# Phase steps shared with GpSimd and cosine arguments as magnitudes, in the tokenizer tables of a vision tower kernel on Trainium2

## The chip, the cores and the metric

One core of a Trainium2 chip runs the whole kernel. The metric is the device time of one execution in microseconds (us); the time of a version is the median of its runs. The engines are TensorE (PE in the profile, PEld for its weight loads), VectorE (DVE), ScalarE (ACT), GpSimd (POOL) and SyncE (SP, whose queue issues most DMAs).

## What is computed

The model makes tokens with a state-space kernel and then runs a gated scan, a mixture of experts, gated linear attention and a second mixture of experts over them. The change touches the tokens alone:

```python
dt = jnp.exp(log_dt)
dt_Lambda = ...                       # dt * Lambda, complex, (128 heads, 64 states)
P = dt_Lambda[..., None] * t          # t = 0 .. 511
P = P - P_max[..., None]
S = jnp.exp(P)
Wc = Wc * num * recip
K = jnp.einsum('chn,hnl->chl', Wc, S).real.astype(jnp.float32)
```

The exponential of a complex number is a decay (an `exp`) times a cosine and a sine of a phase.

## The kernel before, in words

`tokenizer` doesn't make S for 512 values of t. It writes t as a sum of three digits (`STEPS`: 8, 16 and 4 values) and makes a table for each digit: 28 values for 64 heads on each half of the partitions, `ROW` = 1792 columns on 128 partitions. Products of the tables then give S, TensorE contracts it with the weights in eight chunks of 16 heads, and the tokens go to HBM and come back in the layout that the scan layer wants. All later layers depend on these tokens.

The order of the table stage is written out by hand, one function per engine, joined by semaphores:

- `vector` makes the products of phase and digit in two parts, `m` and `kl` (six instructions at L311), and then the phase steps on all 1792 columns: L313 adds the parts, and `sine_args` (L300 to L303) rounds the sum to whole turns, subtracts both parts from it and clamps the result to half a turn. `cosine_args` (L316) makes a second argument, a quarter turn off. Each of these steps waits for the one before it (`c.link`). Then come the same steps for a small table of 256 columns, and two multiplications of sine and cosine by the decay `ke` (L332). L334 negates a part of the sine table and raises `tabr`.
- `scalar` makes the decay with 28 Exps (L417), and then the sine (L421) and the cosine (L422) of the large table, and those of the small one. A table load stands between Exp and Sin.
- `sync` waits for `tabr` and spreads the tables over the partitions by DMA (L187).
- `gpsimd` has nothing to do until the tables have landed; then it makes products of tables for each chunk (L408, L411).

`dch` counts the steps of `vector`, `sines` those of `scalar`, and `br` those of `gpsimd`; `tensor` waits for `br` before each chunk.

Of the kernel before, what the change touches and what calls it, by code (L numbers as in the profile page):

```python
# [11 lines left out]
ALU = mybir.AluOpType  # L12
ACT = mybir.ActivationFunctionType
# [25 lines left out]
MAGIC = 1.5 * 2.0 ** 23  # L39
# [36 lines left out]
def bc(ap, dim, n):  # L76

    shape = list(ap.shape)
    shape[dim] = n
    return ap.to_broadcast(shape)  # L80
# [22 lines left out]
def tokenizer(nc, sem, sb, ps, d, h0, hb, h_in, t_in, stored):  # L103
# [4 lines left out]
    ROW = NK * HH  # L108
# [3 lines left out]
    def group(x, g):  # L112
        at, n = SPANS[g]
        return x[:, at * HH:(at + n) * HH].rearrange("p (h k) -> p h k", k=n)
# [20 lines left out]
    m, kl, mk, ke = (args[:, n * ROW:(n + 1) * ROW] for n in range(4))  # L135
    im, re, spare = powers[:, 0], powers[:, 1], powers[:, 2]
# [7 lines left out]
    by = args[:, 0:2 * HC * TJ].rearrange("p (u h j) -> p u h j", u=2, j=TJ)  # L144
    ob = args[:, 2 * HC * TJ:3 * HC * TJ].rearrange("p (u n) -> p u n", u=2)
    POOL_HEADS = 4
    assert a.at <= TOK_WORDS
    LO, HI = slice(0, NS), slice(NS, P)
    INV = 1.0 / TWO_PI
# [12 lines left out]
    dch = sem("tok_vector_chain")  # L162
    ker = sem("tok_decay_args")
    arg, sines = sem("tok_sine_args"), sem("tok_sines")
    tabr = sem("tok_tables_ready")
    apr, br = sem("tok_factors_in_psum"), sem("tok_b_by_gpsimd")
    ur = sem("tok_u_then_b_by_vector")
    prod, evac = sem("tok_products"), sem("tok_evacuated")

# [12 lines left out]
    def sync(sp):  # L182
        def spread(to, half, src, k):

            frm = LO if k < 2 else HI
            cols = slice(2 * HC * (k % 2), 2 * HC * (k % 2) + 2 * HC)
            sp.dma_start(to[half, :, 2 * HC * k:2 * HC * (k + 1), :], src[frm, :, cols, :]).then_inc(t_in[k], 16)  # L187

        def pair(first, g):
            at, n = SPANS[g]  # L190
            return powers[:, first:first + 2, at * HH:(at + n) * HH].rearrange("p t (h k) -> p t h k", k=n)

        def tables(k):
            spread(low_tab, LO, pair(0, 0), k)
            spread(low_tab, HI, pair(0, 0), k)
            spread(high_tab, LO, pair(1, 1), k)
            spread(high_tab, HI, pair(0, 1), k)

        def factors(k):
            if k:  # L200
                spread(fac_tab, LO, coeffs[:, 0:2], k)
            spread(fac_tab, HI, coeffs[:, 1:3], k)

        h0v = h0.rearrange("h (c i) j -> (c i) h j", i=TI)

        def rows_at(k):
            return slice(k, NH, NHC)

        def rows_of(heads, b0, b1):

            return h0[heads].rearrange("h (c i) j -> h c (i j)", i=TI)[:, b0:b1]

        def store(k, b):
            sp.wait_ge(evac, 2 * k + b + 1)
            for x, half in enumerate((LO, HI)):
                first = k * HC + b * H8 + x * H4
                sp.dma_start(h0v[:, first:first + H4, :],
                             ob[half, k % 2, b * QC:(b + 1) * QC].rearrange("p (h j) -> p h j", j=TJ)).then_inc(stored[k % 2], 16)

        def load_chunk(k):  # L220

            sp.wait_ge(stored[k % 2], 16 * 4 * (k // 2 + 1))
            sp.dma_start(hb[rows_at(k), 0:NB, :], rows_of(slice(k * HC, (k + 1) * HC), 0, NB)).then_inc(h_in[0], 16)

        sp.wait_ge(tabr, 1)
        tables(0)
        sp.wait_ge(tabr, 2)
        sp.wait_ge(t_in[0], 4 * 16)
        factors(0)
        sp.wait_ge(tabr, 3)  # L230
        for k in range(1, 3):
            tables(k)
            factors(k)
        last = NHC - 1
        for k in range(NHC):
            store(k, 0)
            if k >= 2:
                load_chunk(k - 2)
            store(k, 1)
            if k == 0:  # L240
                tables(3)
                factors(3)
        load_chunk(last - 1)
        sp.wait_ge(stored[last % 2], 2 * 16 * NHC)
        heads = slice(last * HC, NH)
        for g in range(NQ):
            sp.dma_start(hb[rows_at(last), 4 * g:4 * g + 4, :], rows_of(heads, 4 * g, 4 * g + 4)).then_inc(h_in[g], 16)

    def vector(v):
# [55 lines left out]
        def spread(x, w):  # L305
            return bc(x.unsqueeze(2), 2, w)

        v.wait_ge(ker, 1)
        for to, x in ((m, fhi), (kl, flo)):
            for g, (at, n) in enumerate(SPANS):  # L310
                c.put(v.tensor_tensor(group(to, g), bc(kt[:, at:at + n].unsqueeze(1), 1, HH), spread(x, n), ALU.mult))  # L311
        c.wait()
        c.link(v.tensor_tensor(mk, m, kl, ALU.add))  # L313
        def cosine_args(out, x):

            return v.scalar_tensor_tensor(out=out, in0=x, scalar=0.25, in1=x, op0=ALU.is_gt, op1=ALU.subtract)  # L316

        c.put(v.memset(quarter, float(np.float32(np.pi / 2))))
        sine_args(im, m, mk, kl)
        cosine_args(re, im).then_inc(arg, 1)  # L320

        k4 = bc(kt2.unsqueeze(1), 1, HH)
        ms, ks, mks, co, si = sm
# [1 line left out]
        c.link(v.tensor_tensor(ks, k4, spread(flo, 4), ALU.mult))  # L325
        c.link(v.tensor_tensor(mks, ms, ks, ALU.add))
        sine_args(si, ms, mks, ks)
        cosine_args(co, si).then_inc(arg, 1)

        for n, t in enumerate((im, re)):  # L330
            v.wait_ge(sines, n + 2)
            c.put(v.tensor_tensor(t, t, ke, ALU.mult))  # L332
        c.wait()
        v.tensor_scalar(ni2, group(im, 1), -1.0, None, ALU.mult).then_inc(tabr, 1)  # L334

# [39 lines left out]
        for k in range(NHC):  # L375
            u = k % 2
            hh = slice(k * HC, (k + 1) * HC)
            fac, i1 = in_psum(u)
            U4 = ub[:, u].rearrange("p h (c i) -> p h c i", i=TI)
            v.wait_ge(apr, k + 1)  # L380
            if k >= 2:
                v.wait_ge(prod, 2 * (k - 1))
            c.put(v.tensor_tensor(U4, bc(wre[:, hh, :].unsqueeze(3), 3, TI), bc(fac[:, 0].unsqueeze(2), 2, NB), ALU.mult))
            for b in range(2):
                h8 = slice(k * HC + b * H8, k * HC + (b + 1) * H8)
                o8 = slice(b * H8, (b + 1) * H8)
                part = ps[:, 4 + b, :].rearrange("p (h c i) -> p h c i", i=TI, c=NB)
                if k:
                    v.wait_ge(ur, 4 * (k - 1) + 2 * b + 1)
                c.link(v.tensor_tensor(part, bc(wim[:, h8, :].unsqueeze(3), 3, TI), bc(fac[:, 1, o8].unsqueeze(2), 2, NB), ALU.mult))  # L390
                v.tensor_tensor(U4[:, o8], U4[:, o8], part, ALU.add).then_inc(ur, 1)
                mine = slice(b * H8 or POOL_HEADS, (b + 1) * H8)
                here = slice(k * HC + mine.start, k * HC + mine.stop)
                small, big = outer(i1[:, mine], D2[:, here])
                v.tensor_tensor(by[:, u, mine].rearrange("p h (b c) -> p h b c", c=SMALL), small, big, ALU.mult).then_inc(ur, 1)  # L395

    def gpsimd(g):
        for k in range(NHC):
            u = k % 2
            hh = slice(k * HC, (k + 1) * HC)  # L400
            if u == 0:
                if k == 0:
                    g.wait_ge(tabr, 3)
                g.wait_ge(t_in[k // 2], 6 * 16 if k else 4 * 16)
            if k >= 2:
                g.wait_ge(prod, 2 * (k - 1))
            small, big = outer(R1[:, hh], D1[:, hh])
            g.tensor_tensor(bx[:, u].rearrange("p h (b c) -> p h b c", c=SMALL), small, big, ALU.mult).then_inc(br, 1)  # L408
            hh = slice(k * HC, k * HC + POOL_HEADS)
            small, big = outer(I1[:, hh], D2[:, hh])  # L410
            g.tensor_tensor(by[:, u, 0:POOL_HEADS].rearrange("p h (b c) -> p h b c", c=SMALL), small, big, ALU.mult).then_inc(br, 1)  # L411

    def scalar(s):
# [4 lines left out]
        ins.then_inc(sines, 1)  # L418
        for n, (sine, cosine) in enumerate(((im, re), (sm[4], sm[3]))):
            s.wait_ge(arg, n + 1)  # L420
            s.activation(sine, sine, ACT.Sin, scale=-TWO_PI).then_inc(sines, 1)  # L421
            s.activation(cosine, cosine, ACT.Sin, bias=quarter, scale=-TWO_PI).then_inc(sines, 1)  # L422

        def factors(k):
# [26 lines left out]
    def tensor(t):  # L451
        for k in range(NHC):
            u = k % 2
            t.wait_ge(br, 2 * k + 2)
            for b in range(2):
                t.wait_ge(ur, 4 * k + 2 * b + 2)
                if k >= 2:
                    t.wait_ge(evac, 2 * (k - 2) + b + 1)
                for h in range(H4):
                    for n, rhs in enumerate((bx, by)):  # L460
                        for x, half in enumerate((LO, HI)):
                            hh = H8 * b + H4 * x + h
                            mm = t.matmul(ps[half, 2 * u + b, h * TJ:(h + 1) * TJ], ub[:, u, hh, :], rhs[:, u, hh, :], start=(n == 0), stop=(n == 1))  # L463
                mm.then_inc(prod, 1)
# [2061 lines left out]
```

## Time and profile before

| | |
|---|---|
| median of 3 runs | 1501.57 us (1500.65 to 1503.5) |
| the profiled execution | 1504.54 us, span of its trace 1502.8 us |
| busy share of the span | PE 89%, DVE 54%, POOL 32%, ACT 26% |
| from the last phase product to the first table DMA | 17.04 to 35.30 us, POOL idle |
| first matmul | 53.93 us |
| granted TensorE clock, mean | 0.965 |

The profile is one execution, and its times are microseconds from the start of the span. A row of the timeline gives start, duration, engine, line, operation, what it writes and reads, and, in brackets, how long the engine had been idle before it and what ended that. All the arrays of the table stage lie in one tensor, `sb`, so that "sb<-sb" is an instruction with all its operands in SBUF, and "sb<-sb,ps" is one with an operand in PSUM. The chain of waits follows the work that ended last back from the end of the kernel.

### The profile page before, as it was taken

How to read it: one execution, taken by the hardware profiler on the slowest of the kernel's cores; microseconds unless marked ns; L12 is line 12 of the kernel's file. 1: busy time of each engine (PE TensorE's matmuls, PEld its weight loads, DVE VectorE, ACT ScalarE, POOL GpSimd, SP SyncE). 2: the span in 40 equal slices, each digit the busy share in tenths (PEclk: the TensorE clock that was granted, in tenths of full speed). 3: DMA queues.
4: the chain of work that ended last, by engine and by line, in shares of the span. 5: the costliest groups of instructions: out<-in, count | busy, mean ns of one | idle time of the engine just before them, and what ended most of it. 6: DMA issues, size and time to landing. Idle time of an engine off the chain costs nothing.

```text
span 1502.8 us, 22388 instructions
## 1 busy us (share of the span) xinstructions
PE 1338.1 (89%) x6727; PEld 1040.0 (69%) x6728; DVE 815.6 (54%) x1685; ACT 387.2 (26%) x764; POOL 473.5 (32%) x343
## 2 busy tenths in 40 slices
PE   0458759999999999499998899999999989999997
PEld 0445348887444444257775788888888879999996
DVE  8976987554222222845668755555555543333332
ACT  3125052211111111333234222333323212222221
POOL 0635320541444443001211057332333223333332
PEclk9988979999999999689999999999999999999999
DMA  4670026005955554400003215656666589777433
GB/s 96 141 182 0 1 95 223 23 16 192 347 89 91 91 90 58 139 23 0 1 1 109 103 51 185 228 199 212 208 207 206 215 311 356 192 199 192 76 70 43
DMA packets 80468, 197.66 MB, mean 132 GB/s; under 512 B 12128, under 2 KB 23264, under 8 KB 76896
## 3 DMA queue, kind: packets, MB, share of 16 engines
q1 hardware_dynamic: 60304, 154.79, 30.3%
q0 software_dynamic: 20096, 42.02, 15.3%
q8 instruction: 35, 0.57, 0.2%
q14 instruction: 33, 0.27, 0.1%
HBM read 112.24 MB, written 81.02 MB: 129 GB/s over the span
## 4 chain that ended last, share of the span: by engine, by line
PE 77%; DVE 13%; issue 4%; ACT 2%; DMA 2%; POOLq 1%; POOL 0%; SPq 0%; DVEq 0%; ACTq 0%
PE ps L1657 25%; PE ps L1724 19%; PE ps L1786 9%; PE ps L2223 6%; PE ps L1812 5%; PE ps L1754 2%; PE ps L576 2%; PE ps L1800 1%; PE ps L2192 1%; DVE held L516 1%; PE ps L817 1%; PE ps L882 1%; PE ps L883 1%; PE ps L1668 1%; DVE held L1412 1%
## 5 line engine op out<-in xcount | busy, mean ns | idle before, releaser
L1724 PE MATMUL ps<-moe_rounded 128*128 128x384 f32 (+2 forms) x1800 | 374.8, 350 | 0.0
L1724 PEld LDWEIGHTS ps<-moe_rounded 128*128 128x128 f32 x1800 | 326.3, 188 | 33.3
L1412 DVE SCALAR_TENSOR_TENSOR held<-ps,moe_scratch,held 128x512 f32<-128x512 f32 (+1 forms) x255 | 187.6, 747 | 181.0 <-PE ps L1657 180.9
L1657 PE MATMUL ps<-moe_expert_parts,moe_rows_parts 128*128 (+1 forms) x1320 | 256.3, 347 | 2.6 <-DVE moe_rows_parts L1436 1.5
L1657 PEld LDWEIGHTS ps<-moe_expert_parts,moe_rows_parts 128*128 128x128 f32 (+1 forms) x1320 | 217.5, 188 | 15.6 <-issue 3.3
L1657 PE MATMUL ps<-moe_rounded 128*128 128x512 f32 (+1 forms) x765 | 216.8, 399 | 11.2 <-DVE moe_rounded L1394 10.9
L1422 DVE TENSOR_TENSOR moe_scratch<-moe_scratch,ps 128x256 f32<-128x256 f32 (+1 forms) x80 | 37.7, 472 | 235.5 <-ACT moe_scratch L1639 235.5
L1657 PEld LDWEIGHTS ps<-moe_rounded 128*128 128x128 f32 (+1 forms) x765 | 137.6, 184 | 36.8 <-DVE moe_rounded L1394 12.3
L1786 PE MATMUL ps<-moe_experts,moe_scratch 128*128 x320 | 144.1, 593 | 0.6 <-issue 0.6
L1517 POOL TENSOR_TENSOR moe_split_parts<-moe_scratch,moe_split_parts 128x704 fp32r<-128x704 f32 (+2 forms) x48 | 88.7, 1854 | 173.3 <-ACT moe_split_parts L1621 173.3
L1501 POOL DMA_INDIRECT slot_tokens<-moe_scratch x68 | 73.7, 1083 | 165.3 <-DVE held L1412 158.6
L1639 ACT ACTIVATE moe_scratch<-ps 128x256 f32<-128x256 f32 (+1 forms) x80 | 34.0, 425 | 332.0 <-PE ps L1786 193.0
L1608 ACT ACTIVATE moe_scratch<-ps 128x384 f32<-128x384 f32 (+2 forms) x75 | 38.7, 516 | 306.8 <-PE ps L1724 306.8
L1786 PEld LDWEIGHTS ps<-moe_experts,moe_scratch 128*128 128x128 f32 x320 | 57.7, 190 | 58.8 <-issue 58.8
L2223 PE MATMUL ps<-gla_rounded 128*128 128x512 f32 x384 | 96.0, 407 | 1.9 <-ACT moe_scratch L2139 1.9
L463 PE MATMUL ps<-sb 128*64 128x128 f32 x512 | 33.5, 290 | 63.4 <-DVE sb L395 56.2
L2223 PEld LDWEIGHTS ps<-gla_rounded 128*128 128x128 f32 x384 | 73.6, 195 | 18.4 <-issue 3.0
L576 PE MATMUL ps<-held,moe_xn 128*128 128x128 f32 (+1 forms) x268 | 40.0, 295 | 48.3 <-DVE moe_xn L565 41.5
L1812 PE MATMUL ps<-moe_experts,moe_scratch 128*128 x160 | 75.4, 593 | 1.1 <-DVE moe_scratch L1444 1.1
L576 PEld LDWEIGHTS ps<-held,moe_xn 128*128 128x128 f32 (+1 forms) x268 | 33.7, 154 | 61.6 <-issue 33.3
L463 PEld LDWEIGHTS ps<-sb 128*64 128x64 f32 x512 | 30.5, 146 | 65.8 <-POOL sb L411 56.6
L1534 POOL DMA_INDIRECT held<-xn_rows,moe_scratch x40 | 39.3, 983 | 94.7 <-PE ps L1754 53.8
(327 smaller groups left out, 1666.8 us busy)
## 6 DMA issues: line engine op xcount, KB each, us to landing
moe_expert_parts<-expert_parts SPq DMA_DIRECT2D x8, 3840.0 KB, 13.3
expert_parts<-moe_split_parts SPq DMA_DIRECT2D x32, 704.0 KB, 3.7
moe_scratch<-in_ffn_gate_up SPq DMA_DIRECT2D x32, 352.0 KB, 5.0
xn_rows<-moe_xn SPq DMA_DIRECT2D x2, 4096.0 KB, 13.3
moe_experts<-in_ffn_gate_up SPq DMA_DIRECT2D x8, 1024.0 KB, 11.0
expert_parts<-moe_split_parts SPq DMA_DIRECT2D x8, 1024.0 KB, 4.6
moe_scratch<-in_ffn_sh_gate_up SPq DMA_DIRECT2D x15, 512.0 KB, 3.4
tokens<-sb SPq DMA_DIRECT2D x32, 128.0 KB, 3.1
```

Of the source, the lines that this page charges most:

```text
L463: mm = t.matmul(ps[half, 2 * u + b, h * TJ:(h + 1) * TJ], ub[:, u, hh, :], rhs[:, u, hh, :], start=(n == 0), stop=(n == 1))
L576: ins = t_eng.transpose(ps_bank[:, k * r:(k + 1) * r], xn[0:r, t, k * P:(k + 1) * P], ident[0:r, 0:r])
L1412: v.scalar_tensor_tensor(out=hb[0:rows, t, :], in0=ps[0:rows, ADDED[t % 3], :], scalar=sg[0:rows, t:t + 1], in1=hb[0:rows, t, :], op0=ALU. ...
L1501: p.indirect_dma_start(out=slots, out_offset=bass.IndirectOffsetOnAxis(ap=pos_u[0:r, j, t:t + 1], axis=0), in_=tab_u[0:r, t, j, :], in_off ...
L1517: p.tensor_tensor(part[0:rows, x, 1, 0:w], raw[0:rows, x, 0:w], part[0:rows, x, 0, 0:w], ALU.subtract).then_inc(plr, 1)
L1534: p.indirect_dma_start(out=xg_of[t % DEEP], out_offset=None, in_=xd, in_offset=bass.IndirectOffsetOnAxis(ap=idx_u[:, t, 0:1], axis=0)).the ...
L1608: s.activation(unit_sil(u, m), unit_banks(u, m)[0], ACT.Silu).then_inc(silr, 1)
L1657: mm = t.matmul(out, lhs(k, x), rhs(k, y), start=(k == 0 and i == 0), stop=(k == ks - 1 and i == 2))
L1724: mm = t.matmul(unit_banks(u, m)[j], weights(k, x, j), xT[y][:, k, unit_cols(m)], start=(k == 0 and i == 0), stop=(k == KD - 1 and i == 2))
L1786: mm = t.matmul(ps[:, u, 0:2 * F], xgT[:, u, k], exg(e, k, 0, 2 * F), start=(k == 0), stop=(k == KD - 1))
L1812: mm = t.matmul(ps[:, 6 + u, :], ehT[0:FR[f], u, f, :], exd(e, f, FR[f]), start=(f == 0), stop=(f == NF - 1))
L2223: mm = t.matmul(out[0:r], xT[:, j % 2, x, k, 0:r], w[:, y, k, :], start=(k == 0 and i == 0), stop=(stop and k == KD - 1 and i == 2))
```

## The change

The last 512 of the 1792 columns (`by_pool`) of the five phase steps and of the two multiplications by the decay go to GpSimd; VectorE keeps 1280 (`by_vector`). The cosine argument is no longer made on VectorE: ScalarE takes the magnitude of the clamped phase (`Abs`) into the cosine's place, in the large table and in the small one. `br` now counts GpSimd's seven new steps first, and `vector`, `scalar` and `sync` wait for it.

```diff
+    CUT = ROW - 512
+    B0 = 7
+    by_vector, by_pool = slice(0, CUT), slice(CUT, ROW)
...
         sp.wait_ge(tabr, 1)
+        sp.wait_ge(br, B0)
         tables(0)
...
+        products_at.append(c.n)
         c.wait()
-        c.link(v.tensor_tensor(mk, m, kl, ALU.add))
-        def cosine_args(out, x):
-
-            return v.scalar_tensor_tensor(out=out, in0=x, scalar=0.25, in1=x, op0=ALU.is_gt, op1=ALU.subtract)
-
+        mine = [x[:, by_vector] for x in (im, m, mk, kl)]
+        c.link(v.tensor_tensor(mine[2], mine[1], mine[3], ALU.add))
         c.put(v.memset(quarter, float(np.float32(np.pi / 2))))
-        sine_args(im, m, mk, kl)
-        cosine_args(re, im).then_inc(arg, 1)
+        sine_args(*mine)
+        v.sem_inc(arg, 1)
...
         sine_args(si, ms, mks, ks)
-        cosine_args(co, si).then_inc(arg, 1)
+        v.sem_inc(arg, 1)
 
         for n, t in enumerate((im, re)):
             v.wait_ge(sines, n + 2)
-            c.put(v.tensor_tensor(t, t, ke, ALU.mult))
+            c.put(v.tensor_tensor(t[:, by_vector], t[:, by_vector], ke[:, by_vector], ALU.mult))
+        v.wait_ge(br, B0)
         c.wait()
...
     def gpsimd(g):
+        x, mm, mmk, kk, e = (t[:, by_pool] for t in (im, m, mk, kl, ke))
+        g.wait_ge(dch, products_at[0])
+        g.tensor_tensor(mmk, mm, kk, ALU.add).then_inc(br, 1)
+        g.wait_ge(br, 1)
+        g.tensor_scalar(x, mmk, MAGIC, -MAGIC, ALU.add, ALU.add).then_inc(br, 1)
+        g.wait_ge(br, 2)
+        g.tensor_tensor(x, x, mm, ALU.subtract).then_inc(br, 1)
+        g.wait_ge(br, 3)
+        g.tensor_tensor(x, x, kk, ALU.subtract).then_inc(br, 1)
+        g.wait_ge(br, 4)
+        g.tensor_scalar(x, x, -0.5, 0.5, ALU.max, ALU.min).then_inc(br, 1)
+        for n, t in enumerate((im, re)):
+            g.wait_ge(sines, n + 2)
+            g.tensor_tensor(t[:, by_pool], t[:, by_pool], e, ALU.mult).then_inc(br, 1)
...
             s.wait_ge(arg, n + 1)
+            if n == 0:
+                s.wait_ge(br, 5)
+            s.activation(cosine, sine, ACT.Abs).then_inc(apr, 1)
             s.activation(sine, sine, ACT.Sin, scale=-TWO_PI).then_inc(sines, 1)
+            s.wait_ge(apr, n + 1)
             s.activation(cosine, cosine, ACT.Sin, bias=quarter, scale=-TWO_PI).then_inc(sines, 1)
...
-            t.wait_ge(br, 2 * k + 2)
+            t.wait_ge(br, B0 + 2 * k + 2)
```

The order of instructions on ScalarE, from the Exps to the cosine of the small table; in brackets the semaphores that a row waits for (`tok_sine_args` is `arg`, `tok_b_by_gpsimd` is `br`). Before:

```order
L417 ACTIVATE sb<-sb 128x64 x27
L421 ACT_TABLE_LOAD
L421 ACTIVATE sb<-sb 128x1792 [waits tok_sine_args]
L422 ACTIVATE sb<-sb 128x1792
L421 ACTIVATE sb<-sb 128x256 [waits tok_sine_args]
L422 ACTIVATE sb<-sb 128x256
```

And now, L441 being the magnitude, L442 the sine and L444 the cosine:

```order
L435 ACTIVATE sb<-sb 128x64 x27
L441 ACTIVATE sb<-sb 128x1792 [waits tok_b_by_gpsimd,tok_sine_args]
L442 ACT_TABLE_LOAD
L442 ACTIVATE sb<-sb 128x1792
L444 ACTIVATE sb<-sb 128x1792 [waits tok_magnitudes_then_factors_in_psum]
L441 ACTIVATE sb<-sb 128x256 [waits tok_sine_args]
L442 ACTIVATE sb<-sb 128x256
L444 ACTIVATE sb<-sb 128x256 [waits tok_magnitudes_then_factors_in_psum]
```

The table load moved from ahead of the wait for the arguments to behind it, and behind the magnitude.

GpSimd, from its first instructions to the first product of tables (L426, L408 before), after the change; before it, L767 was followed by the ISA row and that product:

```order
L767 MEMSET sb 128x128
L404 ISA
L404 TENSOR_TENSOR sb<-sb 128x512 [waits tok_vector_chain]
L406 TENSOR_SCALAR sb<-sb 128x512 [waits tok_b_by_gpsimd]
L408 TENSOR_TENSOR sb<-sb 128x512 [waits tok_b_by_gpsimd]
L410 TENSOR_TENSOR sb<-sb 128x512 [waits tok_b_by_gpsimd]
L412 TENSOR_SCALAR sb<-sb 128x512 [waits tok_b_by_gpsimd]
L415 TENSOR_TENSOR sb<-sb 128x512 [waits tok_sines] x2
L426 TENSOR_TENSOR sb<-sb 128x2048 [waits tok_tables_spread0_then_expert_weights_loaded,tok_tables_ready]
```

Seven instructions of 512 columns came in, each behind a semaphore of DVE, of ScalarE or of GpSimd's own step before it.

## Rows read from the trace of the kernel before

**Rows 1.** The chain of waits, 12 to 53 us: start us, us, what.

```profile
17.04 2.02 DVE sb L313
19.11 1.10 DVE sb L300
...
25.48 2.02 DVE sb L316
...
30.25 0.42 DVE sb L316
30.68 3.88 DVE sb L332 x2
34.58 0.69 DVE sb L334
...
47.93 2.01 DMA sb<-sb
```

**Rows 2.** The timeline, 27.3 to 35.5 us, DVE and ACT.

```profile
27.42 0.42 DVE L324 TENSOR_TENSOR sb<-sb 128x256 f32<-128x256 f32 x1
27.53 1.70 ACT L421 ACTIVATE sb<-sb 128x1792 f32<-128x1792 f32 x1 [10.64 <-DVE sb L316]
...
28.67 0.30 DVE L300 TENSOR_SCALAR sb<-sb 128x256 f32<-128x256 f32 x1
29.00 0.43 DVE L301 TENSOR_TENSOR sb<-sb 128x256 f32<-128x256 f32 x1
29.14 1.77 ACT L422 ACTIVATE sb<-sb 128x1792 f32<-128x1792 f32 x1
```

**Rows 3.** Waits of the SP queue, 0 to 60 us: total us, times, longest.

```profile
SPq L187 <- DVE sb L372: 7.2, 1, 7.2
```

**Rows 4.** The timeline, 707.1 to 709.3 us, DVE and POOL, later layer.

```profile
707.18 0.74 DVE L2010 SCALAR_TENSOR_TENSOR held<-moe_xn,held 128x512 f32<-128x512 f32 x1
707.34 1.74 POOL L2072 TENSOR_TENSOR moe_xn<-moe_scratch 128x512 f32<-128x512 f32 x1 [6.83 <-DVE moe_scratch L1999]
...
708.57 1.06 DVE L2010 SCALAR_TENSOR_TENSOR held<-moe_xn,held 128x512 f32<-128x512 f32 x1
```

**Rows 5.** The timeline, 136 to 141 us, DVE and POOL, scan layer.

```profile
136.37 1.89 DVE L675 TENSOR_TENSOR_SCAN sb<-sb 64x516 f32<-64x516 f32 x1
137.13 2.19 POOL L753 TENSOR_TENSOR held<-held,sb 128x512 f32<-128x512 f32 x1
138.29 2.12 DVE L677 TENSOR_TENSOR_SCAN sb<-sb 64x516 f32<-64x516 f32 x1
```

**Rows 6.** The timeline, 699.0 to 700.5 us, DVE and POOL.

```profile
699.22 1.29 POOL L2072 TENSOR_TENSOR moe_xn<-moe_scratch 128x512 f32<-128x512 f32 x1 [6.83 <-DVE moe_scratch L1999]
699.26 1.28 DVE L551 TENSOR_SCALAR held<-held 128x4 int32<-128x4 int32 x1
```

**Rows 7.** The timeline, 48 to 53 us, the first chunk of products.

```profile
48.33 3.71 POOL L408 TENSOR_TENSOR sb<-sb 128x2048 f32<-128x2048 f32 x1 [47.23 <-DVE sb L372]
...
50.25 0.28 ACT L438 ACTIVATE ps<-sb 128x128 f32<-128x128 f32 x1
...
50.63 1.22 DVE L383 TENSOR_TENSOR sb<-sb,ps 128x1024 f32<-128x1024 f32 x1 [2.39 <-ACT ps L438]
```

**Rows 8.** The timeline, 716.4 to 719.6 us, POOL and DVE.

```profile
716.63 2.87 POOL L2072 TENSOR_TENSOR moe_xn<-moe_scratch 128x512 f32<-128x512 f32 x1 [7.55 <-DVE moe_scratch L1999]
...
716.47 1.89 DVE L565 TENSOR_SCALAR moe_xn<-held 16x512 f32<-16x512 f32 x4
```

**Rows 9.** The timeline, 133 to 135 us, ACT: a table load on the way.

```profile
133.57 1.28 ACT L778 ACT_TABLE_LOAD   x1
134.87 0.39 ACT L778 ACTIVATE sb<-ps 128x258 f32<-128x258 f32 x1
```

**Rows 10.** The timeline, 0 to 1 us, POOL: fills.

```profile
0.26 0.10 POOL L2517 MEMSET const-float32-0.0<- 128x1 f32 x1 [0.26 <-issue]
...
0.75 0.20 POOL L744 MEMSET sb<- 128x128 f32 x1 [0.29 <-POOLq L2517]
```

More of the change, by code:

```diff
@@ L146, in tokenizer @@
     POOL_HEADS = 4
+    CUT = ROW - 512
+    B0 = 7
+    by_vector, by_pool = slice(0, CUT), slice(CUT, ROW)
+    products_at = []
     assert a.at <= TOK_WORDS
@@ L165, in tokenizer @@
     tabr = sem("tok_tables_ready")
-    apr, br = sem("tok_factors_in_psum"), sem("tok_b_by_gpsimd")
+    apr, br = sem("tok_magnitudes_then_factors_in_psum"), sem("tok_b_by_gpsimd")
     ur = sem("tok_u_then_b_by_vector")
@@ L379, in vector @@
             U4 = ub[:, u].rearrange("p h (c i) -> p h c i", i=TI)
-            v.wait_ge(apr, k + 1)
+            v.wait_ge(apr, k + 3)
             if k >= 2:
```

## The prediction

> **What bounds the kernel now.** I read the chain of waits first. From 17.04 us to 47.93 us every piece of it but the last is a Vector (DVE) instruction of the table stage, and then it goes over a DMA to the first product [rows 1]. Nothing runs beside it that could end later: ScalarE sat idle for 10.64 us before the first sine [rows 2], GpSimd for 47.23 us before its first product [rows 7], and the SP queue waited 7.2 us for L372 [rows 3]. So the tokens, and through them all that follows, begin when this chain ends, and a microsecond here is a microsecond of the kernel. The timeline shows how the stage is joined: the phase steps on 1792 columns run from 17.04 to 27.50, the sine starts 0.03 later, at 27.53, and the cosine ends at 30.91. DVE is by then in the small steps, which end at 30.67, and the two multiplications by the decay take it to 34.58, when L334 starts and releases the table DMAs [rows 1, 2]. I take the start of that instruction (L338 after the change) as the measure: what is behind it is the same work in the same order. The DMAs that it releases shift with it, and as SP waits 7.2 us for the next table anyway, they stay covered.
>
> **The change, part by part.**
>
> *DVE's share.* Five phase steps and two multiplications shrink from 1792 to 1280 columns. A two-input step is 2.02 us at 1792 columns and 0.43 at 256, so (2.02 - 0.43)/1536 = 1.04 ns a column, and 1.49 us at 1280; a one-input step is 1.10 and 0.30, so 0.83 us [rows 1, 2]. The cosine arguments (2.02 us large, 0.42 small) leave DVE.
>
> *GpSimd's share.* 512 columns: three two-input steps, two one-input steps, two multiplications. A two-input step of 512 columns is 1.29 us when nothing disturbs it [rows 6]. No row has a one-input step on GpSimd. Below, it can't be cheaper than a fill that only writes: 0.10 us for 1 column and 0.20 for 128 give 0.10 + 512 x 0.8 ns = 0.50 us [rows 10]; above, I take the step with two inputs, 1.29. I take the middle, 0.90, as it reads one stream where the one row reads none and the other two. The Trainium skill (GPSIMD Engine Reference, Engine selection) states that one-input elementwise work runs there at roughly line rate; an estimate by that page is 512 columns at 1.2 GHz, 0.43 us, plus a fixed part, which would take about 0.7 us off the sum below. No row here shows it.
>
> *The two don't run side by side.* Here the change and the trace part. Where GpSimd worked beside DVE in the tokenizer, DVE read one operand from PSUM, and both kept their time (3.71 beside 1.22) [rows 7]. In the changed steps every operand is in SBUF. The rows for that case: a DVE step with two SBUF inputs took 1.06 us instead of 0.74 when a GpSimd step was under way, and GpSimd's took 1.74 instead of 1.29 as DVE's was under way [rows 4]. DVE's scans and GpSimd's additions follow each other in the same way, 1.89, 2.19 and 2.12 us interleaved [rows 5]; even a DVE scalar step of 4 columns waited out the whole GpSimd step, 1.28 us [rows 6]. So they take turns. From rows 4: GpSimd's step ends at 707.34 + 1.74 = 709.08 and takes 1.29, so it began at 707.79, 0.13 before DVE's recorded end (707.92). DVE's next ends at 709.63 and takes 0.74, so it began at 708.89, 0.19 before GpSimd's end. In a turn, then, GpSimd adds its duration less 0.13, DVE its duration less 0.19. DVE waits for its own step before each next one, so GpSimd, already waiting, gets in after each, as in rows 5.
>
> *Phase steps.* DVE's first starts at 17.04 as before; GpSimd hears of the last product a little later and queues behind it. Ends: DVE 18.53; then GpSimd +1.16, DVE +0.64, GpSimd +0.77, DVE +1.30, GpSimd +1.16, DVE +1.30, GpSimd +1.16, DVE +0.64, GpSimd +0.77: 27.43. With 0.03 for the hand-over ScalarE starts at 27.46, against 27.53. DVE's saving is eaten by GpSimd's turns.
>
> *ScalarE.* The magnitude of 1792 columns is a new instruction ahead of the sine; I price it as the sine of that shape, 1.70 us (the one with a bias is 1.77, the other end) [rows 2]. The table load stood behind the last Exp, in idle time; now it stands behind the magnitude, on the path: 1.28 us and 0.02 until the next starts [rows 9]. So the sine starts at 27.46 + 1.70 + 1.30 = 30.46 and ends at 32.16; the cosine starts 0.09 before that end, as now, and ends at 33.84. DVE's small steps, 2.83 us without their cosine arguments (27.42 to 30.25 in rows 1, 2), end near 30.1 and stay hidden; they were what the multiplication waited for. If the magnitude weren't there the sine would again wait for them.
>
> *Multiplications.* DVE 32.19 to 33.68, then in turns GpSimd +1.16, DVE +1.30, GpSimd +1.16: 37.30; the second half of each finds the cosine ready. DVE then waits for GpSimd's seventh step, a wait that is new, and SP waits for the same: 0.10 for such a double wait, as L383 started 0.10 after L438 had ended [rows 7], and L338 starts at 37.40 instead of 34.58: **+2.82 us**. Queued behind it on DVE is the whole rest of the chain; GpSimd has nothing else to do until the tables land.
>
> *Edits at no cost.* Renumbered semaphores, and the small magnitude of 256 columns on ScalarE behind the large cosine: DVE needs the last sine only behind the second pass of exp steps, several microseconds later.
>
> **Sum.** +2.8 us. The profiled execution took 1504.54 us, 3.0 over the median of the runs shown (1501.57); added to the median, 1504.4. The unknown price of the one-input step counts twice: +2.0 at 0.50 us, +3.6 at 1.29, so 1503.6 to 1505.2 for this case by itself. 0.2%, about what a measurement of this kernel tells from no change, is 3.0 us: the forecast lies at that edge.
>
> **Rivals.**
> - *No turns (faster).* If plain steps with two SBUF inputs don't keep GpSimd out, DVE ends its five at 23.30 (three of 1.49, two of 0.83, gaps of 0.03), GpSimd at about 23.2, ScalarE starts at 23.33, the sine ends at 28.03, the cosine at 29.71, the second multiplication at 31.23, and L338 starts at 31.3: -3.3 us, 1498.3. It decides from the first step at 17 us on. For it: rows 7 only, with a PSUM operand. Against it: rows 4 to 6. 10%.
> - *Turns in the phase steps only.* Then the second multiplication follows the cosine and L338 starts at 35.45: +0.9, 1502.4. 5%.
> - *DVE keeps its turn.* In one place GpSimd waited out four DVE steps in a row (2.87 us) [rows 8], but these were independent, with no wait between. If that holds here, GpSimd starts its five only at 23.2 and ends at 29.3: +1.8 on top, 1506.2. A longer hand-over would come to the same sum: the Trainium skill (SBUF — State Buffer, A bandwidth-pool intuition that's wrong (but worth ruling out)) has the loser blocked until DVE's end and some 115 ns more, where rows 4 have 0.13 before the end; an estimate by that page is seven turns of GpSimd at 0.25 more each, 1.7 us. 12% together.
>
> **How the numbers follow.** The turns as summed get 73%. Of that a bit over half lies under +3.0 us (a one-input step under about 1 us), the rest above. Within 0.2%: 0.39 + 0.05 = 0.44; slower: 0.34 + 0.12 = 0.46; faster: 0.10. The range leaves out the first rival: its low end is the case of +0.9 less the 0.9 us by which the lowest run shown lies under the median, 1501.5; its high end is the third rival and 0.3, 1506.5.
>
> **What would show it.** In the timeline from 17 us: GpSimd's and DVE's phase steps longer than 1.29 and 1.49 us, ends interleaved, the last near 27.4; a magnitude of 1.70 us, a table load directly behind it, the sine near 30.5; multiplications near 2.5 us each; L338 near 37.4. Steps at 1.29 and 1.49 us side by side would make it wrong, towards 1498; so would a one-input step on GpSimd far from 0.9 us, by twice the difference; or a table load that has left the path, by 1.3 us.

## The result, and the profile after the change

| | before | after |
|---|---|---|
| median of 8 runs each, alternating on one chip | 1502.18 us (1500.65 to 1505.04) | 1507.24 us (1504.91 to 1509.66) |
| ratio after to before | | 1.0029 [1.002, 1.0039] |
| the profiled execution | 1504.54 us, span 1502.8 | 1509.09 us, span 1507.3 |
| granted TensorE clock, mean | 0.965 | 0.965 |
| start of the instruction that releases the tables | 34.58 us (L334) | 38.72 us (L338) |

The change is slower by about 0.3%: the ratio is +4.4 us of 1502.18, and its interval +3.0 to +5.9 us (the two medians differ by 5.06). The measure of the prediction, the start of L338, moved by 4.14 us; 2.82 were forecast. The timeline of the table stage after the change, DVE, POOL and ACT (start us, duration us, engine, line, operation, what it writes and reads, and in brackets the idle time before it and what ended that):

```profile
17.13 1.49 DVE L320 TENSOR_TENSOR sb<-sb 128x1280 f32<-128x1280 f32 x1
17.18 2.56 POOL L404 TENSOR_TENSOR sb<-sb 128x512 f32<-128x512 f32 x1 [16.10 <-DVE sb L316]
18.66 1.76 DVE L305 TENSOR_SCALAR sb<-sb 128x1280 f32<-128x1280 f32 x1
...
19.83 2.39 POOL L406 TENSOR_SCALAR sb<-sb 128x512 f32<-128x512 f32 x1
20.46 1.78 DVE L306 TENSOR_TENSOR sb<-sb 128x1280 f32<-128x1280 f32 x1
22.27 1.49 DVE L307 TENSOR_TENSOR sb<-sb 128x1280 f32<-128x1280 f32 x1
22.30 2.58 POOL L408 TENSOR_TENSOR sb<-sb 128x512 f32<-128x512 f32 x1
23.80 1.77 DVE L308 TENSOR_SCALAR sb<-sb 128x1280 f32<-128x1280 f32 x1
24.96 1.72 POOL L410 TENSOR_TENSOR sb<-sb 128x512 f32<-128x512 f32 x1
25.71 1.25 DVE L327 TENSOR_TENSOR sb<-sb 128x256 f32<-128x256 f32 x1
26.77 1.99 POOL L412 TENSOR_SCALAR sb<-sb 128x512 f32<-128x512 f32 x1
26.89 0.82 DVE L328 TENSOR_TENSOR sb<-sb 128x256 f32<-128x256 f32 x1
27.75 0.43 DVE L329 TENSOR_TENSOR sb<-sb 128x256 f32<-128x256 f32 x1
28.21 0.70 DVE L305 TENSOR_SCALAR sb<-sb 128x256 f32<-128x256 f32 x1
28.86 1.70 ACT L441 ACTIVATE sb<-sb 128x1792 f32<-128x1792 f32 x1 [13.17 <-POOL sb L412]
```

In turns as forecast: GpSimd's add of 512 columns is recorded as 2.56 us, and DVE's rounding of 1280 columns as 1.76. But GpSimd's one-input steps (L406, L412) are recorded as 2.39 and 1.99 us, and the last of them ends at 26.77 + 1.99 = 28.76 us, not at 27.43. The chain of waits from there:

```profile
26.77 2.00 POOL sb L412
28.86 1.70 ACT sb L441
30.57 1.28 ACT L442
31.87 1.71 ACT sb L442
33.65 5.05 POOL sb L415 x2
38.72 0.69 DVE sb L338
...
52.07 2.02 DMA sb<-sb
```

GpSimd's steps, the magnitude, the table load and the sine now follow each other, then GpSimd's two multiplications. The DMA that landed ahead of the first product began at 47.93 [rows 1] and begins now at 52.07: again 4.14. So the loss arises in the table stage. It is carried on from there, but not to the tenth: the span as a whole is 4.5 longer (1507.3 against 1502.8), and the 0.4 between the two isn't accounted for.

### The profile page after: what moved, and what is told of

Its sections match the earlier page's. It is cut to its first block, busy times and chain, and to the rows that moved or that the text cites. A ratio compares the mean times of both kernels' runs of the same rounds, so it can differ in the third digit from the quotient of the medians.

```text
span 1507.3 us, 22400 instructions
## 1 busy us (share of the span) xinstructions
PE 1338.9 (89%) x6727; PEld 1041.8 (69%) x6728; DVE 814.7 (54%) x1683; ACT 388.9 (26%) x766; POOL 488.9 (32%) x350
## 4 chain that ended last, share of the span: by engine, by line
PE 78%; DVE 12%; issue 4%; ACT 2%; DMA 2%; POOL 1%; POOLq 1%; SPq 0%; DVEq 0%; ACTq 0%
PE ps L1679 25%; PE ps L1746 20%; PE ps L1808 9%; PE ps L2245 6%; PE ps L1834 5%; PE ps L1776 2%; PE ps L598 2%; PE ps L1822 1%; PE ps L2214 1%; DVE held L538 1%; PE ps L839 1%; PE ps L904 1%; PE ps L905 1%; PE ps L1690 1%; DVE held L1434 1%
```

## The experiments

The theory: two engines in turns, GpSimd's one-input step at some 1.93 us in place of 0.90, and magnitude and table load on the path as priced. The rivals differ from run to run and stand in the expectations. "Start" is the start of the releasing instruction, 34.58 before and 38.72 with the change. The runs stand in two sets, each with its own runs of the kernel before: 1503.56 us the median in one (first four rows), 1502.58 in the other.

| | start, us | median, us | ratio to before |
|---|---|---|---|
| magnitudes alone | 34.34 | 1502.24 | 0.9993 [0.9984, 1.0002] |
| magnitudes, early load | 32.88 | 1501.22 | 0.9988 [0.9979, 0.9998] |
| sine first | 32.85 | 1499.34 | 0.998 [0.9971, 0.9989] |
| the change, early load | 37.39 | 1507.38 | 1.0019 [1.0008, 1.003] |
| GpSimd alone, then DVE | 43.75 | 1511.86, one run | not timed |
| multiplications on DVE | 37.63 | 1506.6 | 1.0025 [1.0014, 1.0036] |
| 256 columns | 36.08 | 1504.44 | 1.0013 [1.0001, 1.0025] |
| DVE's operands in PSUM | 35.19 | 1503.71 | 1.0001 [0.9989, 1.0014] |

The starts tell the cases apart to a tenth of a microsecond; the times follow them, but two kernels whose starts are within 1.5 us have overlapping intervals.

**GpSimd alone.** What does one of GpSimd's steps cost when nothing disturbs it? DVE waits until GpSimd has done its steps; two further steps that change nothing (a clamp with one operation, a copy) widen the scale.

```diff
+        v.wait_ge(br, 7)
         mine = [x[:, by_vector] for x in (im, m, mk, kl)]
...
+        g.wait_ge(br, 5)
+        g.tensor_scalar(x, x, -0.5, None, ALU.max).then_inc(br, 1)
+        g.wait_ge(br, 6)
+        g.tensor_copy(mmk, x).then_inc(br, 1)
```

> DVE waits with its phase steps until GpSimd has made its own, so GpSimd's prices stand alone; behind its fifth step GpSimd makes two more that change nothing, a clamp with one operation and a copy, 512 columns each. Theory: two-input steps 1.28 us, one-input steps with two operations 1.92. Rival 1 (the one-input step is cheap, some 0.65 us, and was held up by DVE): 0.65. Rival 2 (GpSimd's steps are slow by themselves, no turns): two-input steps 2.5, one-input 2.4. Open: whether one operation costs less than two. DVE's steps then take 1.49 and 0.83 us undisturbed; start near 44 us, 9 to 10 us over the kernel before.

The timeline of POOL:

```profile
17.20 1.25 POOL L405 TENSOR_TENSOR sb<-sb 128x512 f32<-128x512 f32 x1 [16.11 <-DVE sb L316]
18.54 1.94 POOL L407 TENSOR_SCALAR sb<-sb 128x512 f32<-128x512 f32 x1
20.57 1.26 POOL L409 TENSOR_TENSOR sb<-sb 128x512 f32<-128x512 f32 x1
21.91 1.26 POOL L411 TENSOR_TENSOR sb<-sb 128x512 f32<-128x512 f32 x1
23.25 1.93 POOL L413 TENSOR_SCALAR sb<-sb 128x512 f32<-128x512 f32 x1
25.27 1.49 POOL L415 TENSOR_SCALAR sb<-sb 128x512 f32<-128x512 f32 x1
26.82 0.61 POOL L417 COPY sb<-sb 128x512 f32<-128x512 f32 x1
```

A two-input step with one operation takes 1.25 to 1.26 us, a one-input step with two operations 1.93 to 1.94, one with a single operation 1.49, a copy 0.61. So the number of inputs doesn't set the price: the second operation adds 0.44 us, and even the one-input step with a single operation takes longer than the step with two inputs. What makes that form dear no run shows. The Trainium skill (GPSIMD Engine Reference, Engine selection) puts one-input work at roughly line rate; an estimate by it was 0.43 us and a fixed part. The copy comes near that with its 0.61, the steps of this change don't: 1.93 is four and a half times 0.43.

**DVE's operands in PSUM.** Are they turns, that is, does SBUF keep the two apart? DVE's part of `m` and its working array move to PSUM, so that none of its large phase steps has two inputs in SBUF, or its one input and its output there. GpSimd's arrays stay.

```diff
+        flat = ps[:, :, :].rearrange("p b n -> p (b n)")
+        pm, pw = (flat[:, n * CUT:(n + 1) * CUT] for n in range(2))
...
-        sine_args(*mine)
+        c.link(v.tensor_scalar(mine, pw, MAGIC, -MAGIC, ALU.add, ALU.add))
+        c.link(v.tensor_tensor(pw, mine, pm, ALU.subtract))
+        c.link(v.tensor_tensor(pw, pw, low, ALU.subtract))
+        c.link(v.tensor_scalar(mine, pw, -0.5, 0.5, ALU.max, ALU.min))
```

> The change with DVE's phase steps on PSUM: m and the working array of its 1280 columns lie there, so that none of its five large steps has two inputs in SBUF, and its one-input steps read PSUM. GpSimd's share is as in the change. Theory (turns at SBUF): GpSimd's steps take 1.28 and 1.92 us beside DVE's, DVE's about 1.5 each, both end near 25.4, the magnitude starts at 25.5, start at 35.4, +0.8 us on the kernel before although DVE's own steps are longer than in the change. Rival (GpSimd is slow beside any work of DVE): GpSimd ends at 28.8 or later, start near 38.7.

The timeline, DVE and POOL:

```profile
17.18 1.50 DVE L327 TENSOR_TENSOR ps<-ps,sb 128x1280 f32<-128x1280 f32 x1
17.23 1.26 POOL L414 TENSOR_TENSOR sb<-sb 128x512 f32<-128x512 f32 x1 [16.15 <-DVE sb L323]
18.59 1.94 POOL L416 TENSOR_SCALAR sb<-sb 128x512 f32<-128x512 f32 x1
18.73 1.49 DVE L329 TENSOR_SCALAR sb<-ps 128x1280 f32<-128x1280 f32 x1
...
20.25 1.50 DVE L330 TENSOR_TENSOR ps<-sb,ps 128x1280 f32<-128x1280 f32 x1
20.61 1.27 POOL L418 TENSOR_TENSOR sb<-sb 128x512 f32<-128x512 f32 x1
```

Side by side, GpSimd's steps and DVE's two-input steps have the times that they take alone. GpSimd's first step, 2.56 us with the change, is 1.26, and its last ends at 25.23 instead of 28.76. The work is the same and the place of DVE's operands decides: the waits come from both engines' operands in SBUF. It is dear in one point: DVE's one-input step takes 1.49 us from PSUM, where it takes 0.82 from SBUF to SBUF with nothing beside it; here GpSimd was at work beside it, and no run has it from PSUM alone. And it is no gain over leaving GpSimd out: the start of 35.19 is later than the 34.34 of the magnitudes alone, below.

**The multiplications on DVE.** Both multiplications go back to DVE on all 1792 columns; the phase steps stay shared.

```diff
-    B0 = 7
+    B0 = 5
...
-            c.put(v.tensor_tensor(t[:, by_vector], t[:, by_vector], ke[:, by_vector], ALU.mult))
+            c.put(v.tensor_tensor(t, t, ke, ALU.mult))
...
-        for n, t in enumerate((im, re)):
-            g.wait_ge(sines, n + 2)
-            g.tensor_tensor(t[:, by_pool], t[:, by_pool], e, ALU.mult).then_inc(br, 1)
```

> The change with the two multiplications on DVE alone, 1792 columns; GpSimd keeps the phase steps. Theory: sine at 33.56 as in the change, two multiplications of 2.02 us behind it, start at 37.6, 1.1 us less than the change, +3.0 on the kernel before. Rival (no turns in the multiplications, GpSimd's share saves 0.5 us a piece): start at 38.7 or later.

The start is 37.63, 1.09 earlier: GpSimd's part of the multiplications costs what it was meant to save and a microsecond more. The gain can't be told in the times (1.0025 against 1.0029, with intervals that overlap).

**256 columns.** GpSimd's share is halved.

```diff
-    CUT = ROW - 512
+    CUT = ROW - 256
```

> The change with 256 columns for GpSimd. Theory: DVE 1.76 and 0.96 us, GpSimd 0.75 and 1.06 a step; in turns the phase steps end near 26.7, the sine ends at 31.5, start at 36.1, +1.5 us on the kernel before. Rival (GpSimd's price is a fixed cost of each step, not one by column): phase steps end near 28.5, start near 38, +3.5.

The timeline, DVE and POOL:

```profile
18.91 1.35 DVE L305 TENSOR_SCALAR sb<-sb 128x1536 f32<-128x1536 f32 x1
...
19.54 1.67 POOL L406 TENSOR_SCALAR sb<-sb 128x256 f32<-128x256 f32 x1
20.30 1.83 DVE L306 TENSOR_TENSOR sb<-sb 128x1536 f32<-128x1536 f32 x1
...
25.00 1.67 POOL L412 TENSOR_SCALAR sb<-sb 128x256 f32<-128x256 f32 x1
```

The phase steps end at 26.67 (25.00 + 1.67) and the start is 36.08. So the less GpSimd takes, the sooner it ends: 38.72 with 512 columns, 36.08 with 256, and with none:

**Magnitudes alone.** The kernel before, with the cosine arguments as magnitudes on ScalarE and nothing on GpSimd.

```diff
-        cosine_args(re, im).then_inc(arg, 1)
+        v.sem_inc(arg, 1)
...
+            s.activation(cosine, sine, ACT.Abs).then_inc(apr, 1)
             s.activation(sine, sine, ACT.Sin, scale=-TWO_PI).then_inc(sines, 1)
+            s.wait_ge(apr, n + 1)
```

> ScalarE makes the magnitudes, GpSimd makes nothing; DVE keeps all 1792 columns. Theory (the two engines take turns at SBUF, and GpSimd's one-input step takes 1.92 us): without GpSimd the phase steps end at 25.5 us, the magnitude, the load and the sine follow to 30.3, and the instruction that releases the table DMAs (34.58 before, 38.72 in the change) starts at 34.3; the time is within 0.5 us of the kernel before. Rival (what ScalarE got, 3.0 us of magnitude and load, makes most of the +4.1): that start comes near 37.5, and the time is some 3 us over the kernel before.

The chain of waits:

```profile
24.42 1.10 DVE sb L303
25.61 1.70 ACT sb L417
27.32 1.28 ACT L418
28.61 1.71 ACT sb L418
30.34 3.97 DVE sb L328 x2
34.34 0.69 DVE sb L330
```

Magnitude and load cost more than the cosine arguments that leave DVE, so the sine begins 1.08 us later than before (28.61 for 27.53, [rows 2]); but the small steps no longer hold up the multiplications, which begin 0.34 sooner (30.34 for 30.68, [rows 1]). Magnitudes alone are worth -0.24 at this instruction (-0.31 from the start of the stage, which came 0.07 later), and the whole loss is GpSimd's share: 38.72 - 34.34 = 4.38. Of that 28.76 - 25.52 = 3.24 are the phase steps, 1.09 the multiplications (the run above), and 0.05 are left.

**The table load taken off the path**, with the magnitudes alone and with the whole change: a sine of one column behind the last Exp, whose result nothing reads.

```diff
+        ins = s.activation(cr[:, 0:1], dre[:, 0:1], ACT.Sin)
         ins.then_inc(sines, 1)
```

> As e1, with a sine of one column behind the last Exp, so that the table load falls into ScalarE's idle time. Theory: 1.3 us less than e1, start at 33.0, 1.6 us under the kernel before. Rival (a load on the path costs more than its row, or a magnitude needs a load of its own): 34.3 or later.

> The change with the same early load. Theory: the phase steps end at 28.8 as in the change, the sine starts 1.3 us earlier (30.6), start at 37.4, +2.8 us on the kernel before. Rival (the rest of the path, the small steps of DVE or a turn, takes the place of the load): start at 38 or later.

The start comes 1.46 us sooner with the magnitudes alone (34.34 to 32.88) and 1.33 with the change (38.72 to 37.39): the load was on the path, at its full 1.28 or a little more. It doesn't come back ahead of the sine; the magnitude needs none of its own.

**Sine first.** With the load early, ScalarE can begin with the sine: the phases go to a spare array, the sine reads it and writes `im`, and the magnitude comes behind it, beside DVE.

```diff
-        sine_args(im, m, mk, kl)
+        sine_args(spare, m, mk, kl)
...
+            s.activation(sine, x, ACT.Sin, scale=-TWO_PI).then_inc(sines, 1)
+            if n == 0:
+                s.activation(cosine, x, ACT.Abs).then_inc(apr, 1)
```

> As e2, with the phases in a scratch array, so that ScalarE makes the sine first and the magnitude behind it, in DVE's time for the first multiplication. Theory: the sine ends at 27.3, DVE's small steps at 28.4 are the last wait ahead of the first multiplication, the cosine at 30.7 is that ahead of the second, start at 32.8, 1.8 us under the kernel before. Rival (DVE is not what the stage waits for once ScalarE's part is late): no better than e2.

The chain of waits:

```profile
25.65 1.70 ACT sb L420
27.34 1.60 ACT sb L422
28.96 1.80 ACT sb L424
30.79 2.04 DVE sb L328
32.85 0.69 DVE sb L330
```

Sine, magnitude and cosine (L420, L422, L424) now are the path, and the first multiplication is beside the cosine. The start is 32.85, as the theory had it, but the magnitude first gave 32.88, so the rival (no better) holds as well: the order gave nothing more, since the second multiplication waits for the cosine, behind all three. The 1.9 us between the medians of these two (1501.22 and 1499.34) aren't in the starts, and their intervals overlap: no gain of the one over the other is shown. Against the kernel before, 0.998 [0.9971, 0.9989] is faster by 3.0 us (1.7 to 4.4), and it is the one kernel here whose interval lies more than a microsecond below the kernel before. Its start is 1.73 us earlier; the rest of the 3.0 isn't accounted for, though 1.7 is just inside the interval.

## Why the prediction was wrong, point by point

The time lies 2.8 us above the forecast and 0.7 above the range. 1.3 of these are the start of L338 (38.72 for 37.40). The runs of the kernel before that alternated with the change had a median 0.6 higher than the 1501.57 to which the sum was added. The other 0.9 are the difference between the shift in the trace (4.14) and that of the medians (5.06), within the interval of the ratio.

| | forecast, us | measured, us |
|---|---|---|
| DVE's steps on 1280 columns, undisturbed | 1.49, 0.83 | 1.49, 0.82 |
| GpSimd's two-input step, undisturbed | 1.29 | 1.25 to 1.26 |
| GpSimd's one-input step, undisturbed | 0.90 (0.50 to 1.29) | 1.93 to 1.94 |
| end of the phase steps | 27.43 | 28.76 |
| magnitude, table load | 1.70, 1.28 | 1.70, 1.28 |
| sine's start | 30.46 | 31.87 |
| from the sine's end (start + 1.70) to L338 | 5.24 | 5.15 |
| start of L338 | 37.40 | 38.72 |

**The step that failed** is the price of GpSimd's one-input step: "above, I take the step with two inputs, 1.29". That was taken as an upper bound because one stream is less than two. GpSimd alone takes 1.93 to 1.94 for it, half more than the upper end. The rounding adds and subtracts and the clamp takes a maximum and a minimum, two operations on an element, where the two-input step has one; but that is only 0.44 of it, as one operation on one input already takes 1.49. So the middle was wrong, and so were the ends and with them the range: its high end rested on a rival that didn't happen, not on this price.

**It didn't count twice, a second step that missed.** The prediction said that a price far from 0.9 would shift the end by twice the difference: 2 x 1.03 on +2.82 would be +4.9. The measured shift is 4.14, 0.09 of it from the start of the stage. The reason is in the turns. DVE's two-input steps waited only for the first part of GpSimd's one-input step. With the undisturbed durations: L406 ended at 22.22, so it began at 20.29; L306 beside it ended at 22.24 and takes 1.49, so it began at 20.75, 0.46 behind L406's start, and ran beside the rest. L328 and L412 show the same (ends 27.71 and 28.76, undisturbed 0.43 and 1.93: starts 27.28 and 26.83), and L329 then takes its undisturbed 0.43 inside L412. With 256 columns the wait is half as long: DVE's rounding (L305) ended at 20.26, so L406, taking 0.13 off as in rows 4, began at 20.13; L306 ended at 22.13 and takes 1.76 by DVE's first add in that run, so it began at 20.37, 0.24 behind. DVE's one-input step did wait to the end: the small L305 of 0.30 us was recorded as 0.70 and ended at 28.91, so it began at 28.61, 0.15 before L412's end. As L306 was done by the time GpSimd was, L307 followed it at once, and GpSimd, "already waiting" in the forecast, came 0.03 us too late for that turn.

**What held.** The turns: GpSimd's first step ended at 19.74 and takes 1.26, so it began at 18.48, 0.14 before the recorded end of DVE's add (18.62); 0.13 was taken from rows 4. The Trainium skill (SBUF — State Buffer, SBUF: two separate sides) has one side hold the ports for its whole instruction and the other block fully. The trace agrees for steps with two inputs in SBUF and for DVE's one-input steps, but for those 0.14 us at the end; for DVE's two-input steps beside a one-input step of GpSimd it doesn't, as L306 ran for 1.47 us beside L406, and there the measurement decides. What the same page says under Who interferes with whom would go with it: the second input of a DVE step comes through the shared read interface, so that such a step could go on once GpSimd had read its 512 columns. That the wait is 0.46 us for 512 columns and 0.24 for 256 fits; still it is argued, and no run here shows where GpSimd's reading ends. Magnitude, load and multiplications came as priced (the double wait ahead of L338 took 0.03, not 0.10), and the early load and the multiplications on DVE moved the start by what these prices say.

**The rivals.** *No turns*: fell in the phase steps with the change's own timeline; it is what DVE's operands in PSUM bring about, and the end is then 35.19, not 31.3, since the one-input steps cost 1.93 and the multiplications still take turns. *Turns in the phase steps only*: fell, the multiplications are 5.05 us of GpSimd's. *DVE keeps its turn, or a longer hand-over*: GpSimd missed one turn of five, for the reason above, and no hand-over was longer than in rows 4: where the prediction cites 115 ns after DVE's end, GpSimd began 0.13 to 0.15 us before it in the turns of this trace. The rival's sum, +4.6, came nearest the measured one, through another mechanism.

## What to carry to other kernels

- Price an elementwise step on GpSimd by its form and its operations, not by its inputs alone: a two-operation step on one input took 1.5 times the step with two inputs, a one-operation step 1.2 times. Where no row shows the form, the row of another form is no bound.
- Dividing a chain of dependent SBUF steps between VectorE and GpSimd saved nothing where the two took turns: the start came later the more columns were given away (34.34, 36.08 and 38.72 for 0, 256 and 512). VectorE's operands in PSUM ended the turns in the phase steps, but the start (35.19) was still later than without GpSimd; here the best was to leave GpSimd out.
- A function ahead of another table's function on an idle ScalarE can move a table load from idle time onto the path. A one-column use of the function ahead of the wait put it back (1.3 to 1.5 us).

## What was not expected of the hardware

- GpSimd's prices at 128x512 in f32, undisturbed: copy 0.61 us, one input and one operation 1.49, one input and two operations 1.93 to 1.94, two inputs 1.25 to 1.26; 0.06 to 0.09 between steps that depend on each other.
- A one-input step of GpSimd let DVE's two-input steps run beside it after its first 0.46 us (two places, 20.3 and 26.8 us), and with 256 columns after 0.24. It is worked out from the ends and the undisturbed times; no run tests it by itself. Why the two-operation form takes so long stays open.
- DVE's one-input step on 1280 columns: 0.82 us from SBUF to SBUF, 1.49 from PSUM with GpSimd at work beside it, as much as with two inputs.
